# A graph kernel's gather indices: copied by POOL, once for two quads, in place of DVE

**Trace summary.** One profiled execution on the slowest core, in us unless ns is written; L12 is line 12 of the kernel. 1 busy time (PEld: TensorE's weight loads), 2 busy tenths in 40 slices (PEclk: granted clock), 3 DMA queues, 4 the chain that ended last, 5 costly groups with the idle time before them and its releaser, 6 DMA issues. The chain is left out here.

```text
span 5003.7 us, 81971 instructions
## 1 busy us (share of the span) xinstructions
PE 4283.4 (86%) x17609; PEld 1980.0 (40%) x17609; DVE 2582.0 (52%) x8397; ACT 1751.0 (35%) x5088; POOL 3009.5 (60%) x3138
## 2 busy tenths in 40 slices
PE   9888888888888888888888888888888888888996
PEld 7333333333333333333333333333333333334775
DVE  3455555555555555555555555555555555554556
ACT  2333333333333333333333333333333333332221
POOL 0566666666666666666666666666666666662000
PEclk9999999999999999999999999999999999999998
DMA  5433333333333333333333333333333333333444
GB/s 150 151 95 97 96 96 96 98 96 96 96 95 97 96 96 97 97 96 96 95 97 95 96 95 97 96 96 95 97 96 94 98 96 97 96 97 98 125 126 134
DMA packets 431353, 506.88 MB, mean 101 GB/s; under 512 B 71412, under 2 KB 359569, under 8 KB 430949
## 3 DMA queue, kind: packets, MB, share of 16 engines
q0 software_dynamic: 150144, 256.45, 21.2%
q1 hardware_dynamic: 152658, 133.76, 9.1%
q10 hardware_dynamic: 128530, 116.45, 7.7%
HBM read 426.32 MB, written 80.06 MB: 101 GB/s over the span
## 5 line engine op out<-in xcount | busy, mean ns | idle before, releaser
L549 POOL DMA_INDIRECT rows<-h_table,idx x3128 | 3008.2, 962 | 1537.9 <-issue 1003.8
L481 DVE TENSOR_TENSOR prod<-psw,rows 128x384 f32<-128x384 f32 (+2 forms) x3128 | 1211.9, 449 | 2059.7 <-DMA rows<-h_table,idx 1984.8
L597 ACT ACTIVATE aggsb<-psg 32x160 f32<-32x160 f32 x3128 | 923.4, 295 | 2158.0 <-PE psg L780 2128.5
L759 PE MATMUL psw<-fc,hid 128*128 128x480 f32 x3128 | 1434.7, 582 | 0.0
L768 PE MATMUL pst_e<-prod,sel 128*32 128x448 f32 x6256 | 776.9, 569 | 630.7 <-DVE prod L492 625.6
L759 PEld LDWEIGHTS psw<-fc,hid 128*128 128x128 f32 x3128 | 620.2, 198 | 401.8 <-issue 354.1
L778 PE MATMUL psg<-tsum,shifts 128*128 128x448 f32 x1564 | 717.9, 541 | 1.3 <-ACT tsum L602 1.3
L780 PE MATMUL psg<-tsum,shifts 128*128 128x448 f32 x1562 | 716.1, 540 | 0.0
L602 ACT ACTIVATE tsum<-pst_e 128x448 f32<-128x448 f32 x782 | 425.5, 544 | 495.9 <-PE pst_e L768 476.6
L768 PEld LDWEIGHTS pst_e<-prod,sel 128*32 128x32 f32 x6256 | 124.0, 108 | 1184.3 <-DVE prod L492 1133.0
L750 PE MATMUL psx<-es,fc 128*128 128x256 f32 x1564 | 575.8, 451 | 17.8 <-DMA es<-in_esP 14.3
(11 more groups left out here) (103 smaller groups left out, 1197.8 us busy)
## 6 DMA issues: line engine op xcount, KB each, us to landing
es<-in_esP ACTq DMA_DIRECT2D x782, 128.0 KB, 2.8
agg_table<-aggsb SPq DMA_DIRECT2D x782, 80.0 KB
rows<-h_table,idx POOLq DMA_INDIRECT x3128, 2.7
nag<-agg_table SPq DMA_DIRECT2D x24, 1280.0 KB, 6.0
h_table<-hrow ACTq DMA_DIRECT2D x24, 320.0 KB, 3.7
nxr<-in_x SPq DMA_DIRECT2D x24, 320.0 KB, 6.6
out<-y SPq DMA_DIRECT2D x24, 320.0 KB
e_cols<-in_e4T ACTq DMA_DIRECT2D x8, 686.0 KB, 9.6
```

Source lines behind the costliest of these rows:

```text
L481: return nc.vector.tensor_tensor(out, w_part, ev, ALU.mult)
L549: nc.gpsimd.indirect_dma_start(out=rows[:, j, :], out_offset=None, in_=m.h, in_offset=bass.IndirectOffsetOnAxis(ap=idx[:, j:j + 1], axis=0 ...
L597: ins = nc.scalar.activation(aggsb[r, b, :], picked(psg[r, :], k), ACT.Copy)
L759: ins = nc.tensor.matmul(both[:, 0:256 + WN], hid[:, b, P * c:P * c + P], m.fc2[:], start=True, stop=True)
```

**Timings so far.**

| what | value |
| --- | --- |
| time, median of 3 runs (lowest to highest) | 5005.45 us (5002.65 to 5006.22) |
| the profiled execution's own time | 5005.48 us |
| its span | 5003.7 us |
| PE busy | 4283.4 us (86%) |
| DVE busy | 2582.0 us (52%) |
| ACT busy | 1751.0 us (35%) |
| POOL busy | 3009.5 us (60%), 3128 of its 3138 instructions are gathers |
| 16 DMA engines | 101 GB/s over the span |
| index copies on DVE | 782, 141.3 us in all |

**Computes.**

```python
h_s = s @ lin1_ws * a * _inv(S_IN)
h_v = jnp.einsum('nci,cd->ndi', v, lin1_wv) * a[:, :, None] * _inv(V_IN)
hid = jax.nn.silu(edge_scalars @ fc_w1 * _inv(R))
w = hid @ fc_w2 * _inv(FC_HID)
w1, w2, w3, w4, w5 = jnp.split(w, [64, 128, 160, 192], axis=-1)
es = h_s[edge_src]
ev = h_v[edge_src]
# ... products of w1..w5, es, ev and the four values of the edge: mid_s, mid_v
agg_s = jax.ops.segment_sum(mid_s, edge_dst, num_segments=n) * inv_nn
agg_v = jax.ops.segment_sum(mid_v, edge_dst, num_segments=n) * inv_nn
# ... lin2, gates, skip connection; then the layer norm
```

**Patch.** POOL copies the indices itself, those of the next two quads in one copy, between the fourth and the fifth gather of a pair of quads. Before it copies, it waits for the products of the quads that had the slots before. It waits for indices once in a pair in place of once in a quad. The wait for the gathers at the end of a pair stays. DVE makes no index copies any more in this path. The first and the last rounds are unrolled.

```diff
--- before.py
+++ after.py
@@ -541,24 +541,40 @@
         def _(pool):
             miss = pool.value_load(m.misses[0:1, 0:1], min_val=0, max_val=CHECKS * P)
 
-            def gather(I, u):
-                pool.wait_ge(idx_ready, I * RING + u + 1)
+            def copy_indices(I, v, free):
+
+                if free:
+                    pool.wait_ge(prod_ready, I * RING + 2 * v + 2 - RING)
+                slots = slice(2 * QT * v, 2 * QT * v + 2 * QT)
+                nc.gpsimd.tensor_copy(idx[:, slots], m.src[:, ds((I * RING + 2 * v) * QT, 2 * QT)]).then_inc(idx_ready, 1)
+
+            def pair(I, v, following, free):
+
+                pool.wait_ge(idx_ready, RING // 2 * I + v + 1)
                 pool.sem_inc(idx_seen, 1)
-                for j in range(QT * u, QT * u + QT):
-                    landed = last_loaded[u] if j == QT * u + QT - 1 else rows_loaded[u]
+                for j in range(2 * QT):
+                    slot = 2 * QT * v + j
+                    landed = last_loaded[slot // QT] if j % QT == QT - 1 else rows_loaded[slot // QT]
                     nc.gpsimd.indirect_dma_start(
-                        out=rows[:, j, :], out_offset=None, in_=m.h,
-                        in_offset=bass.IndirectOffsetOnAxis(ap=idx[:, j:j + 1], axis=0)).then_inc(landed, 16)
-                if u % 2:
-                    pool.wait_ge(rows_loaded[u], 16 * (QT - 1) * (I + 1))
-                    pool.sem_inc(idx_seen, 1)
+                        out=rows[:, slot, :], out_offset=None, in_=m.h,
+                        in_offset=bass.IndirectOffsetOnAxis(ap=idx[:, slot:slot + 1], axis=0)).then_inc(landed, 16)
+                    if following and j == QT - 1:
+                        last = v == RING // 2 - 1
+                        copy_indices(I + 1 if last else I, 0 if last else v + 1, free)
+                pool.wait_ge(rows_loaded[2 * v + 1], 16 * (QT - 1) * (I + 1))
+                pool.sem_inc(idx_seen, 1)
 
             with pool.If(miss == 0):
-                with pool.Fori(0, ROUNDS) as I:
-                    for u in range(RING):
-                        gather(I, u)
-                for u in range(REST):
-                    gather(ROUNDS, u)
+                copy_indices(0, 0, False)
+                for v in range(RING // 2):
+                    pair(0, v, True, v == RING // 2 - 1)
+                with pool.Fori(1, ROUNDS - 1) as I:
+                    for v in range(RING // 2):
+                        pair(I, v, True, True)
+                for v in range(RING // 2):
+                    pair(ROUNDS - 1, v, True, True)
+                for v in range(REST // 2):
+                    pair(ROUNDS, v, v < REST // 2 - 1, True)
             with pool.Else():
                 with pool.Fori(0, TILES) as t:
                     pool.wait_ge(g_idx, t + 1)
@@ -647,10 +663,6 @@
         def _(dve):
             miss = dve.value_load(m.misses[0:1, 0:1], min_val=0, max_val=CHECKS * P)
 
-            def indices(I, u):
-
-                return nc.vector.tensor_copy(idx[:, QT * u:QT * u + QT], m.src[:, ds((I * RING + u) * QT, QT)])
-
             def window_hits(I, u):
 
                 tiles = ds((I * RING + u) * QT, 2 * QT)
@@ -658,7 +670,7 @@
                     hot[:, u // 2 % 2, :, :], m.win[:, 0:W8].unsqueeze(1).to_broadcast([P, 2 * QT, W8]),
                     m.local[:, tiles].unsqueeze(2).to_broadcast([P, 2 * QT, W8]), ALU.is_equal).then_inc(hot_ready, 1)
 
-            def products(I, u, first, following):
+            def products(I, u, first):
 
                 q = I * RING + u
                 b = u % 2
@@ -683,26 +695,22 @@
                     m.shift[:].rearrange("p k n -> p (k n)").unsqueeze(1).to_broadcast([P, 2, P]),
                     m.off[:, ds(q, 1), :].rearrange("p o h -> p (o h)").unsqueeze(2).to_broadcast([P, 2, P]),
                     ALU.is_equal).then_inc(shifts_ready, 1)
-                if following:
-                    indices(I + 1, u).then_inc(idx_ready, 1)
 
             with dve.If(miss == 0):
                 nc.vector.memset(prod[:, :, :, V * 7:V * 8], 0.0)
                 for u in range(RING):
-                    indices(0, u).then_inc(idx_ready, 1)
-                for u in range(RING):
-                    products(0, u, u < 2, True)
+                    products(0, u, u < 2)
                 with dve.Fori(1, E4_ROUNDS) as I:
                     for u in range(RING):
-                        products(I, u, False, True)
+                        products(I, u, False)
                 dve.wait_ge(e4_loaded, 16 * E4_PIECES)
                 with dve.Fori(E4_ROUNDS, ROUNDS - 1) as I:
                     for u in range(RING):
-                        products(I, u, False, True)
+                        products(I, u, False)
                 for u in range(RING):
-                    products(ROUNDS - 1, u, False, u < REST)
+                    products(ROUNDS - 1, u, False)
                 for u in range(REST):
-                    products(ROUNDS, u, False, False)
+                    products(ROUNDS, u, False)
             with dve.Else():
                 nc.vector.memset(gsum[:], 0.0).then_inc(g_zero, 1)
                 dve.wait_ge(e4_loaded, 16 * E4_PIECES)
```

**Predicted.** The prediction took POOL's gathers to bound the edge stage, at 11.26 us for each of 391 pairs. It summed 5005 + 125 for the POOL copy - 41 for stretched gathers to about 5090 us, range 4970 to 5165 us.

**After the run.** New time over old: 1.0042, so close to no change.

The changed kernel took 5024.3 us (median of 8 runs, 5018.12 to 5026.66) against 5002.27 us of the kernel before (median of 8 runs). The ratio is 1.0042, with a 95% interval from 1.0031 to 1.0053: slower by 22 us, or 0.42%, a quarter of the 85 us that were forecast.

What follows compares the result with a forecast made beforehand.

Steps and rivals of the forecast that it cites:

- the direction: Whole kernel: the change makes it slower, chance 0.68, against 0.2 for faster and 0.12 for the same.
- the price of the copy: POOL, between a pair's fourth and fifth gather: the 128x8 copy costs 0.32 us a pair, +125 us over 391 pairs.
- a second gap: POOL, beside the copy between two gathers: another idle stretch like the existing one, up to 0.30 us more a pair.
- the small iota: POOL's nearest profiled instruction, 0.12 us, used for the copy's own time because the profile had no copy on POOL.
- way to the other side: POOL's copy wholly overlaps the 0.30 us before the fifth gather and gathers stretch no more: about 4965 us; faster, chance 0.2.
- the 41 us credited for the stretched gathers: POOL's gathers: mean 962 ns against median 949 ns, 13 ns times 3128, gone if DVE's index copies cause it all.

**Why the change made the kernel slower, and the prediction only half right.**

**The main cause: the copy on POOL stands in the sequence that sets the pace, at a place without slack.** POOL's gathers bound the edge stage, eight for a pair of quads in 11.27 us, and what is added between two of them, outside the pause at the end of the pair, is paid 391 times. Adding nothing but such a copy, with a wait of its own, to the kernel before made it slower by a ratio of 1.0055 (1.0041 to 1.0069). Moving the copy behind the eighth gather, where POOL pauses for a landing, brought the changed kernel from 1.0042 to 0.9996 of the kernel before. In the traces the two steps around the copy, from the start of the fourth gather to that of the sixth, grew by 0.088 us a pair, 34 us in all. The step that holds the pause became 0.035 us shorter, 14 us in all. With 0.003 us in the other steps that leaves 0.056 us a pair, the measured 22 us.

**Right: what bounds the stage, and the direction.** The prediction read from the gathers' start times and DVE's waits for them that POOL sets the pace, and that work added in the middle of a pair isn't hidden by the pause. The time from the first gather to the last grew by 21.6 us and the time by 22 us.

**Right: taking the copies from DVE brings nothing by itself.** With 774 index copies of 0.18 us put back on DVE into the changed kernel, it took 1.0031 of the kernel before, against 1.0042 without them. DVE waits some 2000 us for gathered rows; it had the room.

**Wrong in size: the price of the copy, the step that failed.** The step was "So 0.12 to 0.42 us for a pair; I take 0.32 us, times 391 is +125 us". It took a time of 0.12 us for the copy and added up to a second gap of 0.30 us. The copy is 0.20 us long, longer than the 0.12 us taken from the small iota, but it starts without a gap at the end of the fourth gather and leaves 0.16 us before the fifth. The gap became 0.37 us in place of 0.30 us, and the fifth gather 0.023 us longer: 0.088 us in all, 34 us and not 125 us, under the lowest price that was considered. That the old gap was overlapped shows in the kernel with two copies in a row: the second, which has no such gap left, added 0.12 us, where the first had added 0.06 us. The prediction had the case of a wholly overlapped copy as its way to the other side, at 4965 us because it also counted 41 us back; the price of the copy lay between, nearer to nothing than to 0.32 us.

**Wrong in mechanism: the 41 us credited for the stretched gathers.** The step was "13 ns times 3128 is 41 us, which goes if the DVE copies cause it all". They cause no part of it that can be measured. With no index copies on DVE and none in POOL's loop, the eighth gather of a pair took 1.024 us on the mean, against 1.027 us in the kernel before; with DVE's copies put back into the changed kernel it took 0.994 us against 0.992 us. DVE's copy follows its operation `shifts` at once, so it stood beside nearly every stretched gather; what stretches the gather is the operation under way at its start. Of the 297 gathers over 1.0 us in the kernel before, all but the first started while `shifts`, `sel` or `hot` ran, and ended 0.82 us after that operation's end. Eighth gathers that started 0.1 to 0.2 us into `shifts` took 1.081 us on the mean, those that started before it 0.948 us. The Trainium skill, in "SBUF — State Buffer", section "Who interferes with whom", says that a VectorE instruction with two SBUF inputs contends with a GpSimd instruction that reads SBUF, and one with at most one does not, outside its two-port modes. The trace agrees so far: the three operations have both inputs in SBUF, and gathers that ran beside the products alone, which read one input from PSUM, took 0.948 us. By the same section an SBUF-to-SBUF copy on VectorE can contend as well; no run here shows that for a copy of four columns.

**The credit was also too large for any cause.** Of the 40 us by which the gathers of the kernel before exceed 0.949 us each, 31 us are in the eighth gathers. Behind these POOL pauses in any case: in every pair of every trace the wait for the seventh gather's landing ended at least 0.08 us after the eighth gather had ended. Away from the ends of the loop rounds, pairs with an eighth gather under 0.96 us and pairs with one over 1.0 us took 3.56 and 3.58 us from the seventh gather to the next pair in the kernel before, 3.56 us both in the changed kernel. So only some 10 us, almost all in the third gathers, were there to be won. The two errors had opposite signs: without the 41 us the forecast would have been further off.

**What came back, 14 us, was not forecast, and half of it is open.** Some 7 us come from the ends of the 97 loop rounds. There the next pair begins 1.16 us after the wait for the landing has ended in the changed kernel and its four variants, 1.23 us after it in the kernel before and its two variants, the one with the copy added among them; why the new loop turns faster wasn't tried. In the other pairs the step that holds the pause is 0.023 us shorter, another 7 us in all, with a standard error of 0.013 us for the mean of each kernel, so this may be scatter. It does not come from the eighth gather, which is stretched less because the copy shifts gathers 5 to 8 by 0.09 us against DVE's `shifts` (0.992 us in place of 1.027 us): with the copy moved into the pause that gather was as long as before (1.026 us), and the step was 2.360 us against 2.405 us all the same. Open, too, is why a kernel without index copies in the loop, which also fetches the same rows over and over, ran at 0.9956; its gain is in the step that holds the pause, 2.344 us. The form of the waits alone (one wait in a pair in place of two) gave 1.0002.

**What to carry to other kernels.**

Work that is added to the pacing engine costs what the step between its two neighbours grows by, not its own length plus a gap: one small instruction can use the gap that was there, and a second one can't. If it must be on that engine, put it where the engine already waits for something that was issued before it: the same copy there was 23 us cheaper, and only the 0.02 us by which it lengthens the gather behind it stayed. Time that is lost just ahead of such a wait is hidden as well, so it is no credit when it goes. When an instruction stands beside every slow case, look at what stands before it too: here the index copy was beside the stretched gathers only because it followed the operation that stretched them.

**What the runs showed of the hardware.**

- A copy of 128x8 int32 on POOL took 0.20 us and began with no gap at the end of an indirect DMA's preparation; two in a row began 0.14 us apart. Between two such preparations there were 0.30 us, with one copy between them 0.37 us, with two 0.48 us.
- The preparation right after a copy took 0.97 us in place of 0.95 us, whether it followed at once or after 0.99 us of waiting.
- A preparation that started while DVE ran an operation with both inputs in SBUF ended 0.82 us after that operation's end where that was later than its own 0.95 us: 296 of the 297 gathers over 1.0 us in the kernel before, 0.815 to 0.829 us. One that started before the operation, or no more than 0.04 us after its start, was not stretched (0.948 us).
- After the wait for a landing had ended, the next preparation began 0.92 us later within a loop round, in all eight traces, and at the end of a round 1.23 us later in the kernel before, 1.16 us in the changed one.
- Waits whose semaphore had long been raised cost POOL nothing: the step with such a wait in it was 0.004 us longer than its neighbours (1.257 and 1.253 us), and the same 0.004 us with the wait gone (1.254 and 1.250 us).
